# Two graph-attention layers on one core: 303 of 3232 row gathers are made during the edge softmaxes, parked in DRAM and loaded back plainly in the gather stages

## The chip, the cores and the metric

One NeuronCore of a Trainium2 chip. The metric is the device time of one execution of the whole program, in microseconds (us); lower is better. The engines are TensorE (PE), VectorE (DVE), ScalarE (ACT), GpSimd (POOL) and SyncE (SP); DMAs are issued from the queues of SP, ACT and POOL. Three runs of the kernel before took 6257.98, 6261.07 and 6265.99 us.

## The reference

A graph block over 6250 nodes with 256 features and 200000 edges sorted by their destination: layer norm; two graph-attention layers (2 heads of 128, then 1 head of 256); beside them a polynomial attention over the nodes; then a mixture of 8 experts. One attention layer is:

```python
z = (x @ W).reshape(num_nodes, heads, d)
e = el[src] + er[dst]
e = jnp.where(e > 0, e, NEG_SLOPE * e)
m = jax.ops.segment_max(e, dst, num_segments=num_nodes)
ex = jnp.exp(e - m[dst])
s = jax.ops.segment_sum(ex, dst, num_segments=num_nodes)
out = jax.ops.segment_sum(z[src] * (ex / s[dst])[:, :, None], dst, num_segments=num_nodes)
```

## The kernel before

**Stages.** They run one after the other, each behind a barrier of all engines: `first_stage` (layer norm, z of layer one into the DRAM table `ztab`, index tables), `edge_softmax` "a", `gather_and_sum`, `second_projection` (z of layer two into `ztab`), `edge_softmax` "b", `gather_and_mix`, `divide_and_add`, `experts`.

**Steps.** The edges are cut into 1612 steps of at most 128 edges, each inside one block of 128 destinations. A gather stage works through TURNS = 101 turns of RING = 16 steps: 49 tiles of 32 steps (`TOK`, `ROUND`), in which the polynomial attention of 128 nodes is woven in between the steps, then 3 turns of tail. Each step takes the rows z[src] of its 128 edges, 128 x 256 float32 = 128 KB.

**One step of a gather stage, by engine.** POOL issues an indirect DMA that gathers the 128 rows from `ztab` into ring buffer `G[n % 16]` (`gather_rows`, L879 to L908; the issue is L891; a copy of 32 steps' indices, L882, once a tile). Ahead of slots 0 and 8 it waits until ACT has scaled all eight steps that held the slots before (`s_gs`). ACT scales the rows by the softmax weight into `GS` (L979 in stage a, two operations; L1283 in stage b, one). PE multiplies by a one-hot matrix into one of NB banks of PSUM, 3 in stage a and 2 in b (L1025, L1351). DVE adds the bank to the block's slice of the accumulator `acc` (L1118, L1427), and once in 8 steps builds the one-hots of the next 8 (`match_half`, L875).

**The woven work of stage a** is tied to places in the tile: DVE makes a head's key features after steps 1, 5, 9 and so on (L1132, shown as L158), PE sums them after steps 3, 7, 11 (L1035), does 16 small side sums after step 6 (L1043), transposes after 9, projects after 14 and 17; ACT copies the transpose after its step 12 (L994) and so waits there for PE's step 9. DVE and PE work in order, so each place is a point at which one can wait for the other. SP loads a tile of x (L956) and stores a tile of queries (L958). Stage b is alike, with PE's query transposes and ACT's copies of them (L1303) spread over the tile, and three SP DMAs a tile (L1257, L1261, L1263).

**`edge_softmax`, first block (L615 to L748).** 101 units of 16 steps pick the term el[src] of every edge by matmul. Per unit, SP broadcasts 4 KB of indices to 128 partitions (512 KB, L658) into one of SLOTS = 4 buffers; ACT's queue loads two rows of 4 KB into `far` (L634), each when PE is done with the unit four before; DVE compares (`pick`, L727) and reduces (L732, the last five L744); PE has 64 matmuls (L676, L679). POOL issues 50 indirect DMAs that scatter er (L619) and one gather (L623), then nothing; the wait for POOL's and SP's DMAs and a barrier end the block. A second block (scans on DVE, exponentials on ACT) ends the stage. Neither block touches `acc` (128 partitions x 50 x 258 float32), which is cleared at the start of each gather stage (L1102, L1386).

Of the kernel before, what the change touches and what calls it, by code (L numbers as in the profile page):

```python
# [12 lines left out]
P = 128  # L13
# [569 lines left out]

def edge_softmax(nc, sb, pb, sem, gated, ident, iota, elr, er_col, D, T, H, L):

    ctx = ExitStack()
    with ctx:
# [8 lines left out]
        with c1:  # L596
# [13 lines left out]
                "l_dve", "l_pick", "l_mm", "l_read", "l_er", "l_init", "l_table", "l_er_loaded", "l_far_rows", "l_push_ready")  # L610
            s_ones, = S("l_ones")
            s_lo, s_far = [S(*[f"{name}{n}" for n in range(SLOTS)]) for name in ("l_lo", "l_far")]
            rounds = (UNITS - 2) // SLOTS
            left = UNITS - rounds * SLOTS
            with nc.Block() as block:  # L615
                @block.gpsimd
                def _(pool):
                    for k in range(NT):
                        pool.indirect_dma_start(er_dram, bass.IndirectOffsetOnAxis(ap=T["first_edge"][:, k:k + 1], axis=0),  # L619
                                                elr[:, k, er_col:er_col + H], None, bounds_check=P * COLS - 1,  # L620
                                                oob_is_err=False).then_inc(s_er, 16)
                    pool.wait_ge(s_tab, 16)
                    pool.indirect_dma_start(init[:, :], None, D["terms"], bass.IndirectOffsetOnAxis(  # L623
                        ap=T["first_dst"][:, 0:1], axis=0)).then_inc(s_init, 16)
                    pool.wait_ge(s_er, NT * 16)
                    pool.wait_ge(s_init, 16)

                @block.scalar
                def _(act):
                    def load_far(first, n, r):  # L630
                        gated(act, "act", s_mm, first + (n + 1))
                        for a in range(2):
                            row = D["far"][a][bass.ds(first * (UA * P) + n * UA * P, UA * P)]
                            act.dma_start(far[64 + 32 * a:65 + 32 * a, r, :], row.rearrange("(a e) -> a e", a=1)).then_inc(s_far[r], 16)  # L634
# [3 lines left out]
                    with act.Fori(0, rounds) as i:  # L638
                        for r in range(SLOTS):
                            load_far(i * SLOTS, r, r)  # L640
                    for r in range(left):
                        act.wait_ge(s_mm, rounds * SLOTS + r + 1)
                        for a in range(2):
                            row = D["far"][a][(rounds * SLOTS + r) * UA * P:(rounds * SLOTS + r + 1) * UA * P]
                            act.dma_start(far[64 + 32 * a:65 + 32 * a, r % SLOTS, :], row.rearrange("(a e) -> a e", a=1)).then_inc(s_far[r % SLOTS], 16)
                    act.wait_ge(s_tab, 16)
# [263 lines left out]

def gather_and_sum(nc, sb, pb, sem, gated, ident, iota, ztab, qtab, xtab, mix, keep, acc, T):

    ctx = ExitStack()
    with ctx:
# [35 lines left out]
        with nc.Block() as block:  # L950
            @block.sync
            def _(sp):
                sp.dma_start(xk[:, :], xtab[0:P, :]).then_inc(s_xl, 16)
                with sp.Fori(0, TOK) as i:
# [255 lines left out]

def gather_and_mix(nc, sb, pb, sem, gated, ident, iota, ztab, qtab, xtab, mix, acc, T):

# [4 lines left out]
    with ctx:  # L1217
        sem = ctx.enter_context(phase_semaphores(nc))
        t = lambda name, shape, dt=F32: sb("w_" + name, shape, dt, at=ctx)
        H = 1  # L1220
        NB = 2
# [25 lines left out]
        with nc.Block() as block:  # L1247
            @block.sync
            def _(sp):
# [3 lines left out]
                sp.dma_start(q[:, :], qtab[0:P, :]).then_inc(s_ql, 16)  # L1253
                with sp.Fori(0, TOK) as i:
# [335 lines left out]
def attention_layers(nc, sb, pb, sem, dram, gated, ident, iota, acc, elr, ztab, qtab, xtab, mix, x, src, dst, W1, al1, ar1, b1, b2, W2, al2, ar2,  # L1590
                     Wqkv, bqkv, Wproj, bproj, temp):
    ctx = ExitStack()
    with ctx:
        sem = ctx.enter_context(phase_semaphores(nc))
        t = lambda name, shape, dt=F32: sb(name, shape, dt, at=ctx)
        D = {"src_lo": dram("src_lo_d", (P * COLS,), BF16), "far": [dram(f"far{n}", (P * COLS,), BF16) for n in range(2)],
             "er1": dram("er1", (P * COLS, 1), F32),
# [15 lines left out]
        with keys:  # L1613
# [310 lines left out]
```

## Time and profile before

| | us |
|---|---|
| median of 3 runs (lowest, highest) | 6261.07 (6257.98, 6265.99) |
| the profiled execution's own time | 6261.69 |
| its span, first to last instruction | 6260.0 |
| edge softmax a, first and second block | 184 to 506, 506 to 588 |
| gather stage a | 588 to 2650 |
| edge softmax b, first and second block | 2762 to 2983, 2983 to 3027 |
| gather stage b | 3027 to 5065 |
| experts | 5098 to 6260 |

Busy shares of the span: PE 81%, DVE 58%, ACT 44%, POOL 53%; mean granted TensorE clock 0.936 of full. How to read it: the shares are averages over stages with different limits, so the profile is read stage by stage. Times in the trace are us from the start of the span.

### The profile page before, as it was taken

The numbers are of one execution on the slowest core, as the hardware profiler recorded it, in microseconds if no ns is written. First come the engines' busy times: TensorE is split into PE (matmuls) and PEld (weight loads), VectorE is DVE, ScalarE is ACT, GpSimd is POOL, SyncE is SP. The second block draws the span as 40 slices with busy tenths as digits, with TensorE's granted clock in tenths as the row PEclk, the third lists the DMA queues.
The fourth block names the chain that finished last, engine by engine and source line by source line (L and its number), as shares of the span: only waits on it lengthen the run. The fifth ranks groups of instructions, "written<-read, shape, count | busy, mean of one in ns | idle before, by whom it ended". The sixth has DMA issues, their size and how long they took to land. (4 is left out here: it accounts for less than half of the span.)

```text
span 6260.0 us, 140135 instructions
## 1 busy us (share of the span) xinstructions
PE 5067.6 (81%) x33230; PEld 3614.6 (58%) x33230; DVE 3659.9 (58%) x7385; ACT 2773.9 (44%) x6841; POOL 3297.1 (53%) x3539
## 2 busy tenths in 40 slices
PE   5794777887877788769588888888888859999999
PEld 3693443444433444348466666656666638888888
DVE  5787777767677666658665556666565552222222
ACT  4001455555555555420355555555555523333333
POOL 5401777777777777620477777777777720000000
PEclk9896999999999999989799999999999969999999
DMA  6551333333333333348233333333333340000000
GB/s 214 142 181 60 110 110 110 110 109 111 111 110 111 111 110 109 98 106 280 80 115 114 114 114 114 115 114 114 114 115 114 114 118 6 6 5 7 5 7 6
DMA packets 292027, 627.86 MB, mean 100 GB/s; under 512 B 80837, under 2 KB 159427, under 8 KB 291848
## 3 DMA queue, kind: packets, MB, share of 16 engines
q0 software_dynamic: 160832, 428.90, 23.9%
q1 hardware_dynamic: 116820, 195.26, 9.5%
q10 hardware_dynamic: 14328, 3.14, 0.7%
q8 instruction: 21, 0.34, 0.0%
q14 instruction: 26, 0.21, 0.0%
HBM read 582.16 MB, written 44.88 MB: 100 GB/s over the span
## 5 line engine op out<-in xcount | busy, mean ns | idle before, releaser
L891 POOL DMA_INDIRECT g_row<-ztab,g_idx x1616 | 1544.1, 955 | 488.1 <-issue 432.5
L891 POOL DMA_INDIRECT w_row<-ztab,w_idx x1616 | 1532.5, 948 | 486.5 <-issue 427.1
L1351 PE MATMUL w_ps<-w_scaled,w_onehot 128*128 128x257 f32 x3232 | 1123.5, 439 | 355.7 <-ACT w_scaled L1283 244.1
L979 ACT ACTIVATE g_scaled<-g_row,ex 128x128 f32<-128x128 f32 x3232 | 1081.0, 393 | 643.1 <-DMA g_row<-ztab,g_idx 607.5
L1025 PE MATMUL g_ps<-g_scaled,g_onehot 128*128 128x258 f32 x3232 | 1017.6, 427 | 224.5 <-ACT g_scaled L979 103.0
L1283 ACT ACTIVATE w_scaled<-w_row,ex 128x256 f32<-128x256 f32 x1616 | 812.2, 508 | 870.1 <-DMA w_row<-ztab,w_idx 865.5
L1427 DVE TENSOR_TENSOR acc<-acc,w_ps 128x257 f32 x1616 | 681.5, 422 | 763.7 <-PE w_ps L1351 682.3
L1025 PEld LDWEIGHTS g_ps<-g_scaled,g_onehot 128*128 128x128 f32 x3232 | 591.5, 203 | 798.0 <-ACT g_scaled L979 466.7
L1118 DVE TENSOR_TENSOR acc<-acc,g_ps 128x258 f32 x1616 | 683.0, 423 | 565.1 <-PE g_ps L1025 378.8
L1351 PEld LDWEIGHTS w_ps<-w_scaled,w_onehot 128*128 128x128 f32 x3232 | 530.3, 202 | 679.4 <-ACT w_scaled L1283 539.5
L1722 DVE SCALAR_TENSOR_TENSOR acc<-f_pY,f_wt,acc 128x256 f32 (+1 forms) x400 | 175.2, 479 | 842.8 <-PE f_pY L1857 842.8
L1785 ACT ACTIVATE f_h<-f_pH,f_add,f_mul 128x256 f32<-128x256 f32 x800 | 408.5, 561 | 560.5 <-PE f_pH L1836 560.5
L1035 PE MATMUL g_pK<-g_KF,g_vpad 128*33 128x512 f32 (+2 forms) x800 | 458.6, 658 | 206.5 <-DVE g_KF L158 204.2
L1338 PEld LDWEIGHTS w_qY<-KVS,w_QT 128*128 128x128 f32 x3136 | 397.4, 191 | 25.8 <-ACT w_QT L1303 13.1
L1338 PE MATMUL w_qY<-KVS,w_QT 128*128 128x33 f32 x3136 | 385.5, 267 | 0.0
L1836 PE MATMUL f_pH<-f_h,f_w 128*128 128x256 f32 x1600 | 381.8, 381 | 0.5
L1836 PE MATMUL f_pH<-f_xT,f_w 128*128 128x256 f32 x1600 | 379.9, 380 | 0.9 <-ACT f_xT L1791 0.9
L1857 PE MATMUL f_pY<-f_wo,f_h 128*128 128x256 f32 x1600 | 380.5, 381 | 0.0
L1836 PEld LDWEIGHTS f_pH<-f_xT,f_w 128*128 128x128 f32 x1600 | 304.9, 191 | 42.9 <-issue 1.3
L1857 PEld LDWEIGHTS f_pY<-f_wo,f_h 128*128 128x128 f32 x1600 | 300.0, 190 | 47.1 <-issue 8.3
L1836 PEld LDWEIGHTS f_pH<-f_h,f_w 128*128 128x128 f32 x1600 | 300.1, 190 | 45.5 <-issue 6.7
L1324 PE MATMUL w_qT<-ident,w_QF 128*128 128x128 f32 x1764 | 284.5, 287 | 9.9 <-DVE w_QF L158 9.7
(432 smaller groups left out, 6365.8 us busy)
## 6 DMA issues: line engine op xcount, KB each, us to landing
l_loa<-src_lo_d SPq DMA_DIRECT2D x101, 512.0 KB
l_lob<-src_lo_d SPq DMA_DIRECT2D x101, 512.0 KB
g_row<-ztab,g_idx POOLq DMA_INDIRECT x1616
w_row<-ztab,w_idx POOLq DMA_INDIRECT x1616
xtab<-acc SPq DMA_DIRECT2D x1, 6400.0 KB, 22.3
ztab<-zs SPq DMA_DIRECT2D x50, 128.0 KB
g_x<-xtab SPq DMA_DIRECT2D x50, 128.0 KB
ztab<-z_zs SPq DMA_DIRECT2D x50, 128.0 KB
```

The source lines that it names most:

```text
L891: pool.indirect_dma_start(G[n][:, :], None, ztab, bass.IndirectOffsetOnAxis(ap=idx[:, slot, first + n:first + n + 1], axis=0)).then_inc(s_ ...
L979: ins = act.activation(GS[:, m, h * w:h * w + w], G[m][:, h * w:h * w + w], ACT.Copy, scale=T["ex"][:, bass.ds(at + n, 1), h])
L1025: pe.matmul(ps[n % NB][:, :], OH[:, m, :], GS[:, m, :], start=True, stop=True).then_inc(s_mm, 1)
L1035: pe.matmul(pK[h % BANKS][0:rows, :], values, KF[:, h % KEPT * MAIN:(h % KEPT + 1) * MAIN], start=False, stop=False, skip_group_check=True ...
L1118: dve.tensor_tensor(to, to, ps[n % NB][:, :], ALU.add).then_inc(s_add, 1)
L1283: act.activation(GS[:, m, 0:C], G[m][:, :], ACT.Copy, scale=T["ex"][:, bass.ds(at + n, 1), 0]).then_inc(s_gs, 1)
L1338: mm = pe.matmul(flat[:, h * V1:(h + nh) * V1], QT[:, g % 3, c % 4, :], rhs, start=False, stop=c == CH - 1, skip_group_check=True)
L1351: pe.matmul(ps[n % NB][:, :], OH[:, m, :], GS[:, m, :], start=True, stop=True).then_inc(s_mm, 1)
L1427: dve.tensor_tensor(to, to, ps[n % NB][:, :], ALU.add).then_inc(s_add, 1)
L1785: ins = act.activation(h[:, e % 2, c, :], p[e % 2][:, c, :], ACT.Relu, bias=add[:, layer, k:k + 1], scale=mul[:, layer, k:k + 1])
L1836: mm = pe.matmul(p[e % 2][:, m, :], w[:, e, c, m * P:m * P + P], h_of(c), start=c == 0, stop=c == 1)
L1857: mm = pe.matmul(pY[e % 2][:, u, :], h2[:, e % 2, c, u * P:u * P + P], wo[:, e, c, :], start=c == 0, stop=c == 1)
```

## The change

The rows of some steps are gathered ahead. During the first block of each softmax, after its 50 scatters, POOL gathers the rows of the steps in ring slots 7 and 15 (stage a: 2 of 16, 202 steps) or slot 15 (stage b: 1 of 16, 101 steps) into `acc`, in chunks of 8 steps over 6 places. ACT's queue stores each chunk (1 MB) to a DRAM table. In the gather stages POOL leaves these steps out, and SP loads each of them as a plain 128 KB DMA into the same ring buffer, with the same semaphore. The loops of ACT in the softmax are unrolled. The diff, cut to its core:

```diff
+CHUNK = 8
+CHUNKS = 6
+AHEAD = {"a": ((7, 15), 29, 27), "b": ((15,), 41, 40)}
+
+def staged_steps(L):
+    return [t * 16 + n for t in range(TURNS) for n in AHEAD[L][0]]
@@ edge_softmax, gpsimd, after the 50 scatters
+                    for k, chunk in enumerate(chunks):
+                        if k >= CHUNKS:
+                            pool.wait_ge(s_away[k % CHUNKS], k // CHUNKS * 16)
+                        for j, at in enumerate(chunk):
+                            pool.indirect_dma_start(acc[:, k % CHUNKS * CHUNK + j, 0:C], None, ztab, bass.IndirectOffsetOnAxis(
+                                ap=T["src_of"][:, at:at + 1], axis=0)).then_inc(s_ahead[k % CHUNKS], 16)
                     pool.wait_ge(s_tab, 16)
                     pool.indirect_dma_start(init[:, :], None, D["terms"], bass.IndirectOffsetOnAxis(
@@ edge_softmax, scalar
+                    def load_far(u):
+                        act.wait_ge(s_mm, u + 1)
                         for a in range(2):
...
+                    def store_rows(k):
+                        size, at = len(chunks[k]), k % CHUNKS * CHUNK
+                        act.wait_ge(s_ahead[k % CHUNKS], (k // CHUNKS * CHUNK + size) * 16)
+                        act.dma_start(D["rows" + L][k * CHUNK * P:(k * CHUNK + size) * P, :].rearrange("(j p) c -> p j c", p=P),
+                                      acc[:, at:at + size, 0:C]).then_inc(s_away[k % CHUNKS], 16)
...
+                    away = {begin + pace * k // 8: k for k in range(len(chunks))}
+                    for u in range(UNITS):
+                        load_far(u)
+                        if u in away:
+                            store_rows(away[u])
+                    for u, k in away.items():
+                        if u >= UNITS:
+                            store_rows(k)
+                    for n in range(CHUNKS):
+                        act.wait_ge(s_away[n], (len(chunks) - n + CHUNKS - 1) // CHUNKS * 16)
@@ gather_rows
-            pool.indirect_dma_start(G[n][:, :], None, ztab, bass.IndirectOffsetOnAxis(
-                ap=idx[:, slot, first + n:first + n + 1], axis=0)).then_inc(s_row[n], 16)
+            if n not in AHEAD[L][0]:
+                pool.indirect_dma_start(G[n][:, :], None, ztab, bass.IndirectOffsetOnAxis(
+                    ap=idx[:, slot, first + n:first + n + 1], axis=0)).then_inc(s_row[n], 16)
@@ new
+def load_rows(sp, gated, rows, G, s_gs, s_row, i, n, L):
+    places = AHEAD[L][0]
+    each = 2 * len(places)
+    at = bass.ds(i * (each * P) + (n // RING * len(places) + places.index(n % RING)) * P, P)
+    gated(sp, "sp", s_gs, i * ROUND + (n + 1))
+    sp.dma_start(G[n % RING][:, :], rows[at, :]).then_inc(s_row[n % RING], 16)
@@ gather_and_sum, sync, tile i
                     sp.wait_ge(s_xs, i + 1)
                     sp.dma_start(xk[:, :], xtab[bass.ds(i * P + P, P), :]).then_inc(s_xl, 16)
+                    for n in (23, 31):
+                        load(i, n)
+                    for n in (7, 15):
+                        load(i + 1, n)
                     sp.wait_ge(s_qn, i + 1)
                     sp.dma_start(qtab[bass.ds(i * P, P), :], qn[:, :]).then_inc(s_qs, 16)
@@ gather_and_mix, sync, tile i
                     sp.dma_start(xt[:, :], xtab[bass.ds(i * P, P), :]).then_inc(s_xl, 16)
+                    load(i, 31)
                     sp.wait_ge(s_f16, i + 2)
                     sp.wait_ge(s_l, i + 1)
                     sp.dma_start(q[:, :], qtab[bass.ds(i * P + P, P), :]).then_inc(s_ql, 16)
+                    load(i + 1, 15)
                     sp.wait_ge(s_res, i + 2)
                     sp.dma_start(xtab[bass.ds(i * P, P), :], res[:, :]).then_inc(s_st, 16)
```

Ahead of the loops SP loads slots 7 and 15 (stage b: 15) of the first turn, and behind them those of the last two turns. Each load waits by `s_gs` for ACT's scaling of the step that held the slot before.

## Rows read from the trace of the kernel before

**Rows 1.** The page's costliest groups, POOL's gathers of stages a and b.

```profile
L891 POOL DMA_INDIRECT g_row<-ztab,g_idx x1616 | 1544.1, 955 | 488.1 <-issue 432.5
L891 POOL DMA_INDIRECT w_row<-ztab,w_idx x1616 | 1532.5, 948 | 486.5 <-issue 427.1
```

**Rows 2.** Windows: length, busy us of PE, PEld, DVE, ACT, POOL; clock, DMA share, GB/s.

```profile
16.00:20.00 4.00, 0.00 (x0) 0.00 (x0) 4.00 (x4) 0.00 (x0) 0.00 (x0) 1.00 1.09 350
33.00:40.00 7.00, 0.00 (x0) 0.00 (x0) 5.74 (x16) 0.00 (x0) 0.08 (x1) 1.00 1.02 423
...
300.00:350.00 50.00, 49.92 (x1095) 49.19 (x1093) 42.55 (x35) 0.00 (x0) 0.00 (x0) 1.00 0.56 183
589.00:2650.00 2061.00, 1623.55 (x5344) 839.91 (x5344) 1448.04 (x3292) 1128.60 (x3381) 1556.41 (x1666) 0.94 0.38 109
...
2860.00:2900.00 40.00, 37.13 (x1369) 35.95 (x1366) 35.42 (x44) 0.00 (x0) 0.00 (x0) 1.00 0.82 280
3195.00:5003.00 1808.00, 1496.42 (x8102) 1108.94 (x8101) 1084.97 (x2206) 979.21 (x2022) 1375.57 (x1486) 0.96 0.39 114
```

**Rows 3.** Timeline of DVE in stage a: the one-hots that open tiles 1, 2, 4, 5, 10, 48.

```profile
648.66 1.22 DVE L875 TENSOR_TENSOR g_onehot<-g_numbers,dst_of 128x1024 f32<-128x1024 f32 x1 [0.69 <-DVE g_numbers L1174]
...
689.91 1.23 DVE L875 TENSOR_TENSOR g_onehot<-g_numbers,dst_of 128x1024 f32<-128x1024 f32 x1 [0.64 <-DVE g_numbers L1174]
...
771.23 1.22 DVE L875 TENSOR_TENSOR g_onehot<-g_numbers,dst_of 128x1024 f32<-128x1024 f32 x1 [0.62 <-DVE g_numbers L1174]
...
809.62 1.22 DVE L875 TENSOR_TENSOR g_onehot<-g_numbers,dst_of 128x1024 f32<-128x1024 f32 x1 [0.62 <-DVE g_numbers L1174]
...
1006.59 1.22 DVE L875 TENSOR_TENSOR g_onehot<-g_numbers,dst_of 128x1024 f32<-128x1024 f32 x1 [0.62 <-DVE g_numbers L1174]
...
2549.37 1.22 DVE L875 TENSOR_TENSOR g_onehot<-g_numbers,dst_of 128x1024 f32<-128x1024 f32 x1 [0.62 <-DVE g_numbers L1174]
```

**Rows 4.** Timeline of PE and ACT in stage a: key sums in tiles 4 and 5; ACT's transpose copy.

```profile
775.41 1.02 PE L1035 MATMUL g_pK<-g_KF,g_vpad 128*33 128x512 f32 x2 [1.57 <-DVE g_KF L158]
...
813.81 1.82 PE L1035 MATMUL g_pK<-g_KF,g_vpad 128*33 128x512 f32 x2 [1.58 <-DVE g_KF L158]
...
703.16 0.37 ACT L994 COPY g_xT<-g_pQ 128x256 f32<-128x256 f32 x1 [9.29 <-PE g_pQ L1065]
```

**Rows 5.** Timeline of DVE in stage b: the one-hots that open tiles 1, 4 and the tail.

```profile
3082.06 1.22 DVE L875 TENSOR_TENSOR w_onehot<-w_numbers,dst_of 128x1024 f32<-128x1024 f32 x1 [0.22 <-PE w_ps L1351]
...
3195.27 1.22 DVE L875 TENSOR_TENSOR w_onehot<-w_numbers,dst_of 128x1024 f32<-128x1024 f32 x1 [0.18 <-issue]
...
5003.09 1.23 DVE L875 TENSOR_TENSOR w_onehot<-w_numbers,dst_of 128x1024 f32<-128x1024 f32 x1
```

**Rows 6.** Softmax a: POOL's last DMA, its scatters from 205 to 253 us, DVE's last reduction.

```profile
252.72 0.99 POOL L623 DMA_INDIRECT l_inita<-terms,first_dst  x1 [0.30 <-issue]
...
L619 POOL DMA_INDIRECT er<-elr,first_edge x35 | 38.0, 1087 | 10.7 <-issue 10.7
...
503.75 1.82 DVE L744 TENSOR_REDUCE l_vala<-l_b0a 128x32 f32<-128x1600 f32 x1 [1.06 <-PE l_b0a L679]
```

**Rows 7.** Softmax b, timeline: DVE's first comparison, POOL's last DMA, DVE's last reduction.

```profile
2781.30 0.75 DVE L727 TENSOR_SCALAR l_pickb<-l_lob,l_ownb 128x2048 bf16<-128x2048 bf16 x1 [10.97 <-DMA l_lob<-src_lo_d]
...
2830.20 1.35 POOL L623 DMA_INDIRECT l_initb<-terms,first_dst  x1 [0.30 <-issue]
...
2981.61 0.99 DVE L744 TENSOR_REDUCE l_valb<-l_b0b 128x16 f32<-128x800 f32 x1 [0.63 <-PE l_b0b L679]
```

**Rows 8.** The view of DMA issues: count, KB each, median us from issue to landing.

```profile
xtab<-acc SPq DMA_DIRECT2D x1, 6400.0 KB, 22.3
...
w_x<-xtab SPq DMA_DIRECT2D x49, 128.0 KB, 2.4
```

More of the change, by code:

```diff
@@ L581, in _, with edge_softmax @@
                     act.copy(to, pW[:, :, :]).then_inc(s_wc, 1)
-def edge_softmax(nc, sb, pb, sem, gated, ident, iota, elr, er_col, D, T, H, L):
+def edge_softmax(nc, sb, pb, sem, gated, ident, iota, elr, er_col, D, T, H, L, acc, ztab):
     ctx = ExitStack()
@@ L611, in edge_softmax @@
             s_ones, = S("l_ones")
+            s_ahead, s_away = [S(*[f"l_{name}{n}" for n in range(CHUNKS)]) for name in ("ahead", "away")]
+            steps = staged_steps(L)
+            chunks = [steps[k:k + CHUNK] for k in range(0, len(steps), CHUNK)]
+            _, begin, pace = AHEAD[L]
             s_lo, s_far = [S(*[f"{name}{n}" for n in range(SLOTS)]) for name in ("l_lo", "l_far")]
@@ L637, in _ @@
                     act.wait_ge(s_rows, 1)
[L638 to L645, printed above, removed]
+                    away = {begin + pace * k // 8: k for k in range(len(chunks))}
@@ L952, in _, with load, tile @@
             def _(sp):
-                sp.dma_start(xk[:, :], xtab[0:P, :]).then_inc(s_xl, 16)
-                with sp.Fori(0, TOK) as i:
+                def load(i, n):
+                    load_rows(sp, gated, rows, G, s_gs, s_row, i, n, L)
+                def tile(i):
                     sp.wait_ge(s_xs, i + 1)
                     sp.dma_start(xk[:, :], xtab[bass.ds(i * P + P, P), :]).then_inc(s_xl, 16)
+                    for n in (23, 31):
+                        load(i, n)
+                    for n in (7, 15):
+                        load(i + 1, n)
                     sp.wait_ge(s_qn, i + 1)
                     sp.dma_start(qtab[bass.ds(i * P, P), :], qn[:, :]).then_inc(s_qs, 16)
+                sp.dma_start(xk[:, :], xtab[0:P, :]).then_inc(s_xl, 16)
+                for n in (7, 15):
+                    load(0, n)
+                with sp.Fori(0, TOK) as i:
+                    tile(i)
+                for t in range(1, TAIL):
+                    for n in (7, 15):
+                        load(TOK, t * RING + n)
                 sp.wait_ge(s_xl, 16 + TOK * 16)
@@ L1208, in _, with gather_and_mix @@
                         add_rows(i * RING + TOK * ROUND, n)
-def gather_and_mix(nc, sb, pb, sem, gated, ident, iota, ztab, qtab, xtab, mix, acc, T):
+def gather_and_mix(nc, sb, pb, sem, gated, ident, iota, rows, ztab, qtab, xtab, mix, acc, T):
     ctx = ExitStack()
@@ L1253, in _, with load, tile @@
                 sp.dma_start(q[:, :], qtab[0:P, :]).then_inc(s_ql, 16)
-                with sp.Fori(0, TOK) as i:
+                def load(i, n):
+                    load_rows(sp, gated, rows, G, s_gs, s_row, i, n, L)
+                def tile(i):
                     sp.wait_ge(s_res, i + 1)
                     sp.dma_start(xt[:, :], xtab[bass.ds(i * P, P), :]).then_inc(s_xl, 16)
+                    load(i, 31)
                     sp.wait_ge(s_f16, i + 2)
@@ L1261, in _ @@
                     sp.dma_start(q[:, :], qtab[bass.ds(i * P + P, P), :]).then_inc(s_ql, 16)
+                    load(i + 1, 15)
                     sp.wait_ge(s_res, i + 2)
                     sp.dma_start(xtab[bass.ds(i * P, P), :], res[:, :]).then_inc(s_st, 16)
+                load(0, 15)
+                with sp.Fori(0, TOK) as i:
+                    tile(i)
+                for t in range(1, TAIL):
+                    load(TOK, t * RING + 15)
                 sp.wait_ge(s_st, 16 + TOK * 16)
@@ L1595, in attention_layers @@
         t = lambda name, shape, dt=F32: sb(name, shape, dt, at=ctx)
-        D = {"src_lo": dram("src_lo_d", (P * COLS,), BF16), "far": [dram(f"far{n}", (P * COLS,), BF16) for n in range(2)],
+        D = {"rowsa": dram("rows_a", (len(staged_steps("a")) * P, C), F32), "rowsb": dram("rows_b", (len(staged_steps("b")) * P, C), F32),
+             "src_lo": dram("src_lo_d", (P * COLS,), BF16), "far": [dram(f"far{n}", (P * COLS,), BF16) for n in range(2)],
              "er1": dram("er1", (P * COLS, 1), F32),
```

24 lines of the change are left out of this document (11 added, 13 removed).

## The prediction

> **What bounds the kernel now.** I read by stage: groups of the page, then windows, then timelines.
>
> The two gather stages are 4100 us of the 6260. In the page's groups a gather occupies POOL for (1544.1 + 488.1) / 1616 = 1.26 us in stage a and 1.25 us in b [rows 1]; nearly all of the idle part is issue, so POOL works without a pause and looks like the bound of both. The windows show the others less busy: PE 79%, DVE 70%, ACT 55% in a; 83%, 60%, 54% in b [rows 2].
>
> Whether POOL is the bound is read from the tile period, 32 steps from one opening one-hot to another. POOL alone needs 32 x 1.25 + 0.4 (index copy) = 40.4 us. In b it fits: tiles 4 to 48 take (5003.09 - 3195.27) / 45 = 40.17 us. But tiles 1 to 3 take 37.74 [rows 5]: there POOL had filled the ring while DVE cleared the accumulator, and what is seen is the pace of DVE, PE and ACT. So in b 2.4 us a tile are there to be had.
>
> In a it does not fit. Tiles 1 to 47 average (2549.37 - 648.66) / 47 = 40.44 us. Tiles 1 to 9, also just behind the clearing, average (1006.59 - 648.66) / 9 = 39.77, and tile 1 takes 41.25, though rows were ready: ACT stood 9.29 us at its transpose copy for PE's step 9 [rows 3, 4]. Tile 4 takes 38.39 us. So the chain of DVE and PE alone, each in order and waiting for the other at the features and key sums (1.57 us before the first key sum of every tile [rows 4]), takes 38.4 us, and up to 41.2. What differs is the clock: the same two matmul records last 1.02 us in tile 4 and 1.82 in tile 5 [rows 4], nearly the ratio of 2.4 and 1.2 GHz; the mean granted clock of the stage is 0.94 [rows 2], that is, some 12% of it at the lower level. POOL's 40.4 lies inside the chain's own 38.4 to 41.2.
>
> The softmaxes' first blocks: a is bound by PE (49.9 of 50 us busy) with 183 GB/s of DMA; b by DVE and PE in turn (35.4 and 37.1 of 40) with 280 GB/s, DMA share 0.82 [rows 2]. POOL is free from 252.7 and 2830.2 on; the blocks' work ends at 505.6 and 2982.6 [rows 6, 7].
>
> **The change part by part.**
>
> *Gather b, POOL relieved of 101 gathers.* A tile keeps 30 gathers: 40.17 - 2 x 1.25 = 37.7 us, and the chain's 37.7 lies right there; two equal paces coupled by a ring lose a little, so 38.0. Saved: (40.17 - 38.0) x 45 = 98 us. Tiles 0 to 3 save nothing. The tail is paced by POOL to its end: 3 x 1.25 = 4 us. Sum 102; bounds 85 (38.35 a tile) and 118 (chain 37.64).
>
> *Gather a, POOL relieved of 202.* POOL would need 28 x 1.25 + 0.4 = 35.4 us; the chain decides. The nearest rows are tiles 1 to 9: 39.77, three of them at 41.2 and six alternating 38.4 and 40.05, 39.2 on average. Only the starved tiles between can fall away, and I expect mostly the alternating pattern: 39.4. Saved: (40.44 - 39.4) x 49 = 51 us. Bounds: 38.4 throughout, 100 saved; 41.2 throughout, 37 lost.
>
> *SP's loads.* 202 and 101 issues; SP otherwise has two or three DMAs a tile, and a 128 KB load lands in 2.4 us [rows 8]. Each is released when ACT has scaled the step 16 before, about 19 us before its row is wanted. In SP's order the store of queries stands behind slot 15's load (ACT is ahead of DVE there), the result's store in b behind ACT's last step of the tile, the next x behind s_xs as before: nothing late. Nothing added; at worst a tile's last load slips by one SP wait of a few us, still inside 19.
>
> *Softmax a, POOL.* 202 gathers now stand ahead of the initial gather. The nearest row is the scatter beside DVE's comparisons: 1087 ns, with 10.7/35 = 0.31 idle, 1.39 us [rows 6]; an undisturbed one takes 0.98, so contention is 0.11, and a gather is 0.945 + 0.30 + 0.11 = 1.35. From 252.7 to 505.6 that is 187 gathers; 15 more at 1.25, the initial one 1.3: POOL ends at 525.6. The last two rows must land, be stored and land: some 3.5 us (2.4 for 128 KB [rows 8]). The block ends at about 529 in place of 505.6: **+24**. Bounds: 1.25 each, +8; 1.40 with slow stores, +40. The scans wait behind the barrier for it.
>
> *Softmax a, DMA.* Wanted: 183 + 97 (128 KB / 1.35) + 105 (stores, 1 MB in 3.4 units) = 385 GB/s. Seen in this trace: 350 GB/s for loads and 423 where stores and loads mix [rows 2]; I take 375. The units then stretch some 3%, 6 us, hidden behind POOL's overhang, which is the cover.
>
> *Softmax b.* POOL: 101 x 1.35 = 136 us from 2830, done at 2966, before 2982. DMA is another matter. From unit 41 on a unit wants 0.52 MB of indices, 0.21 of stores (1 MB in 5 units), 0.17 of gathers: 0.91 MB, and a unit lasts 1.88 us (44 DVE instructions, two a unit, in 40 us is 1.82 [rows 2]). At 375 GB/s it needs 2.43 us: 60 x 0.55 = **+32**. Bounds: 423 GB/s 2.15, +16, and below that +5 if gathers are mostly done earlier; 350 GB/s 2.60, +43; +60 if the queues also disturb each other.
> The page "DMA: Bandwidth & Descriptors" of the Trainium skill, section "Where 436 GB/s comes from", says that HBM to SBUF transfers are held to about 358 GB/s a core; by that unit b would need 2.54 us and the block +40. The 423 GB/s of 33 to 40 us [rows 2] speaks against it as a ceiling for mixed traffic.
>
> *ACT.* Its loops are unrolled and it computes nothing in this block; 39 store issues and waits. Behind a store wait only the next two far rows, wanted four units later (11.8 us in a, 7.5 in b). Covered in a; in b a 1 MB store at a third of the bandwidth takes 8 us, so a little of it is inside the +32.
>
> *Clearing `acc`, barriers, experts.* As before: the clearing stands behind the barrier already.
>
> **Sum:** -102 - 51 + 24 + 32 = -97. The profiled execution's own 6261.7 becomes 6165; the runs' median is 6261.1, 0.6 below it, so 6164.
>
> **The rivals.**
>
> *A. POOL is the bound of both stages.* For it: POOL never pauses, ACT waits for rows in nearly every step. Against: tile 1's 41.25 with rows ready. It would give 303 x 1.25 = 379 less, +56: 5938. Chance 0.07.
>
> *B. Gather a gains nothing, since the lower clock stays.* Tiles near 41.2: +37 in place of -51, total 6252; at 40.4, 6215. For it: runs of tiles at 41.2 exist both with and without rows ready. Against: six tiles of 39.2. Chance 0.14.
> The page "TensorE: Matmul & The Clock Gate" of the Trainium skill, section "A second HAM failure mode: psum-queue depth-cycling", lays such oscillation to short idles between groups of matmuls that cycle through banks; by that rule a better feed would not end it. Tile 1 agrees.
>
> *C. The stores choke the far rows (slower).* 38 stores of 1 MB share ACT's queue with rows that PE waits for. If each stalls the units by more than 4.0 us (153 gained / 38), the change loses. For it: the far rows have only 7.5 us in b, and 6400 KB took 22.3 us once [rows 8], 3.5 for 1 MB, three times that in a crowd. Against: 11.8 us of lead in a, where 26 of them are. At 5.5 us each: 6262 - 153 + 209 = 6318. Chance 0.06.
>
> *D. The rows loaded by SP come late*, so that each of 303 waits costs about 1 us: gather a as now, b only half, 6265. Nothing but SP's order speaks for it. Chance 0.04.
>
> **How the numbers follow.** My case has 0.69; its own range, from the bounds, is 6090 to 6230. Adding B's upper part gives 6090 to 6240 for 8 in 10. About 0.2% (12.5 us) is what a measurement of this kernel can tell from no change. Faster by more: my case, A and most of B, 0.88. Within: the end of B and part of D, 0.06. Slower: C and the rest of D, 0.06.
>
> **What would show it.** Gather b's tiles at 37.7 to 38.3. Gather a's tiles between 38.4 and 41.2 with POOL now pausing at its gates; tiles near 36 would prove A. Softmax a's last DVE reduction near 511 and POOL's last gather near 526; softmax b's last reduction near 3015 less the shift, with comparisons waiting for indices. Reductions later than that by 4 us a store would be C. I am wrong if gather a moves by more than 100 us, or if a softmax grows by more than 60.

## The result, and the profile after

Four runs of the changed kernel took 6207.08 to 6236.22 us, median 6219.48; the kernel before took 6261.38. The ratio is 0.9934, 95% interval 0.991 to 0.9959: 42 us faster (26 to 56). 97 were predicted. The profiled execution took 6236.2, the slowest of the four; its span is 6234.5, 25.5 less than before.

POOL's groups on the page of the changed kernel (what was L891 is now L920; L640 is new):

```profile
L920 POOL DMA_INDIRECT w_row<-ztab,w_idx x1515 | 1434.4, 947 | 461.0 <-issue 425.6
L920 POOL DMA_INDIRECT g_row<-ztab,g_idx x1414 | 1347.3, 953 | 457.4 <-issue 433.4
...
L640 POOL DMA_INDIRECT acc<-ztab,src_of x303 | 313.5, 1035 | 117.9 <-issue 91.1
```

The 303 gathers have moved, and POOL's count fell by 202 and 101 as the change says. The windows of the changed kernel answer to [rows 2] (length, busy us of PE, PEld, DVE, ACT, POOL; clock, DMA share, GB/s):

```profile
300.00:350.00 50.00, 44.75 (x972) 43.87 (x973) 37.39 (x31) 0.00 (x0) 38.73 (x38) 1.00 1.03 366
2850.00:2890.00 40.00, 33.02 (x1189) 31.39 (x1190) 31.45 (x37) 0.00 (x0) 30.91 (x30) 1.00 0.95 333
2890.00:2960.00 70.00, 41.30 (x1369) 39.70 (x1366) 35.50 (x43) 0.00 (x0) 50.87 (x50) 0.80 0.87 308
625.00:2665.00 2040.00, 1600.99 (x5331) 844.03 (x5332) 1434.38 (x3282) 1026.79 (x3381) 1357.49 (x1464) 0.94 0.38 110
3148.00:4953.00 1805.00, 1515.81 (x8647) 1190.88 (x8645) 1159.88 (x2354) 974.01 (x2161) 1368.56 (x1484) 0.97 0.42 122
```

In softmax a the DMA engines are now full, and PE is busy 44.8 of 50 us where it was 49.9 [rows 2]. In softmax b PE's busy share falls from 0.93 to 0.59 between 2890 and 2960 us. Gather a's clock is still 0.94. The third one-hot of a tile is its mark here, as the opening one was in [rows 3, 5]; these are the marks of the first tile and of the 49th, of either stage:

```profile
655.46 1.21 DVE L903 TENSOR_TENSOR g_onehot<-g_numbers,dst_of 128x1024 f32<-128x1024 f32 x1
...
2580.00 1.21 DVE L903 TENSOR_TENSOR g_onehot<-g_numbers,dst_of 128x1024 f32<-128x1024 f32 x1
...
3148.41 1.22 DVE L903 TENSOR_TENSOR w_onehot<-w_numbers,dst_of 128x1024 f32<-128x1024 f32 x1
...
4952.88 1.22 DVE L903 TENSOR_TENSOR w_onehot<-w_numbers,dst_of 128x1024 f32<-128x1024 f32 x1
```

Both pairs span 48 tiles: (2580.00 - 655.46) / 48 = 40.09 us in a, (4952.88 - 3148.41) / 48 = 37.59 in b. From first one-hot to last, gather a went from 2036.0 to 2022.2 us (-14) and gather b from 2010.4 to 1888.3 (-122). Gather a's first one-hot comes 35.5 us later (softmax a; 2.7 of them lie ahead of its first comparison, at 207.0 for 204.3, where the kernels are alike), and what lies between the gather stages, softmax b in it, grew from 397.7 to 470.9 (+73). The four sum to -28, the span's -25.5 but for some 2 us elsewhere. So gather b gave more than was forecast, gather a less, and **softmax b cost more than twice its term**.

How the softmaxes end, in the changed kernel's timeline (POOL's last gathers, DVE's last reductions), against [rows 6, 7]:

```profile
524.25 0.95 POOL L640 DMA_INDIRECT acc<-ztab,src_of  x1 [0.30 <-issue]
525.50 1.13 POOL L643 DMA_INDIRECT l_inita<-terms,first_dst  x1 [0.30 <-issue]
...
536.53 1.82 DVE L772 TENSOR_REDUCE l_vala<-l_b0a 128x32 f32<-128x1600 f32 x1 [4.92 <-PE l_b0a L707]
...
3010.58 1.12 POOL L640 DMA_INDIRECT acc<-ztab,src_of  x1 [0.30 <-issue]
3012.00 0.95 POOL L643 DMA_INDIRECT l_initb<-terms,first_dst  x1 [0.30 <-issue]
...
3076.39 0.99 DVE L772 TENSOR_REDUCE l_valb<-l_b0b 128x16 f32<-128x800 f32 x1 [0.76 <-PE l_b0b L707]
```

POOL ends in a where it was computed, 525.5 for 525.6; but the units end at 536.5 and not at 511. In b, POOL was to be done long before the units, and is, though it is slow. What PE waited for in softmax b is in its groups from 2780 to 3080 us (idle before, and by whom ended), for its two banks, first of the changed kernel, then of the kernel before (2760 to 2990):

```profile
L704 PE MATMUL l_b0b<-l_pushb,l_farb 128*128 128x50 bf16 x816 | 94.9, 189 | 86.8 <-DMA l_farb<-far 74.5 <-DVE l_pickb L755 8.3 <-issue 2.8
...
L704 PE MATMUL l_b1b<-l_pushb,l_farb 128*128 128x50 bf16 x800 | 91.0, 187 | 20.1 <-DMA l_farb<-far 12.3 <-DVE l_pickb L755 3.3 <-issue 2.8
```

```profile
L676 PE MATMUL l_b0b<-l_pushb,l_farb 128*128 128x50 bf16 x816 | 89.6, 185 | 39.7 <-DMA l_farb<-far 28.0 <-DVE l_pickb L727 11.1 <-issue 0.4
```

The waits for `far` rows went from 28.0 us (25.3 of it the start of the block) to 74.5 + 12.3 = 86.8 over the two banks (28.5 of it the start). Four of 9.8 to 11.9 us, 43.5 together, make most of the rest, as PE's and POOL's timelines of the changed kernel show:

```profile
2909.47 0.22 PE L704 MATMUL l_b0b<-l_pushb,l_farb 128*128 128x50 bf16 x1 [11.87 <-DMA l_farb<-far]
...
2942.98 0.22 PE L704 MATMUL l_b0b<-l_pushb,l_farb 128*128 128x50 bf16 x1 [11.87 <-DMA l_farb<-far]
...
2974.27 0.22 PE L704 MATMUL l_b0b<-l_pushb,l_farb 128*128 128x50 bf16 x1 [9.80 <-DMA l_farb<-far]
```

```profile
2941.89 0.94 POOL L640 DMA_INDIRECT acc<-ztab,src_of  x1 [4.22 <-DMA rows_b<-acc]
...
2973.66 0.94 POOL L640 DMA_INDIRECT acc<-ztab,src_of  x1 [11.08 <-DMA rows_b<-acc]
```

A store (`rows_b<-acc`) lands, POOL is released, and 1.1 or 0.6 us later PE gets the two 4 KB rows that stood behind that store in ScalarE's queue. PE also comes back at the lower clock after each of these waits: 0.80 in the window, where it had been 1.00.

### The profile page after: what moved, and what is told of

It is laid out like the page before. It is cut to its first block and busy times, and to the rows that moved or that the text cites. A ratio compares the mean times of both kernels' runs of the same rounds, so it can differ in the third digit from the quotient of the medians.

```text
span 6234.5 us, 140610 instructions
## 1 busy us (share of the span) xinstructions
PE 4983.7 (80%) x33230; PEld 3639.0 (58%) x33230; DVE 3656.7 (59%) x7385; ACT 2604.3 (42%) x6841; POOL 3313.6 (53%) x3539
## 5 line engine op out<-in xcount | busy, mean ns | idle before, releaser
L920 POOL DMA_INDIRECT w_row<-ztab,w_idx x1515 | 1434.4, 947 | 461.0 <-issue 425.6
L920 POOL DMA_INDIRECT g_row<-ztab,g_idx x1414 | 1347.3, 953 | 457.4 <-issue 433.4
L1415 PE MATMUL w_ps<-w_scaled,w_onehot 128*128 128x257 f32 x3232 | 1057.4, 424 | 318.6 <-DVE acc L1491 195.3
L1078 PE MATMUL g_ps<-g_scaled,g_onehot 128*128 128x258 f32 x3232 | 995.8, 424 | 194.9 <-DVE acc L1171 129.6
L1032 ACT ACTIVATE g_scaled<-g_row,ex 128x128 f32<-128x128 f32 x3232 | 983.1, 389 | 134.5 <-DMA g_row<-ztab,g_idx 85.1
L1347 ACT ACTIVATE w_scaled<-w_row,ex 128x256 f32<-128x256 f32 x1616 | 739.9, 504 | 205.7 <-DMA w_row<-ztab,w_idx 199.7
L1367 ACT COPY w_QT<-w_qT 128x512 f32<-128x512 f32 x441 | 257.6, 584 | 476.8 <-PE w_qT L1388 474.8
L640 POOL DMA_INDIRECT acc<-ztab,src_of x303 | 313.5, 1035 | 117.9 <-issue 91.1
```

The lines of the kernel that those rows point to most:

```text
L1032: ins = act.activation(GS[:, m, h * w:h * w + w], G[m][:, h * w:h * w + w], ACT.Copy, scale=T["ex"][:, bass.ds(at + n, 1), h])
L1078: pe.matmul(ps[n % NB][:, :], OH[:, m, :], GS[:, m, :], start=True, stop=True).then_inc(s_mm, 1)
L1347: act.activation(GS[:, m, 0:C], G[m][:, :], ACT.Copy, scale=T["ex"][:, bass.ds(at + n, 1), 0]).then_inc(s_gs, 1)
L1415: pe.matmul(ps[n % NB][:, :], OH[:, m, :], GS[:, m, :], start=True, stop=True).then_inc(s_mm, 1)
```

## The experiments

Every ratio is to the kernel before on the same chip. Stage times are of each kernel's profiled execution, read from DVE's timeline: "softmax" from the first to the last reduction of its first block, "gather" from first to last one-hot, "tile" the mean of gather a's first 47 tiles. The kernels of e4, e5 and f1 to f4 sum rows other than those that the edges name, so they are for timing only. A stage time is of one execution: where the code of a stage is the same, softmax b differs by up to 10 us (259.5 to 269.8), gather a with slots 7 and 15 relieved by 30 (1992.4 to 2022.2), gather b by 5.

| kernel | ratio (95%) | softmax a | gather a | tile a | softmax b | gather b |
|---|---|---|---|---|---|---|
| before | 1 | 293.0 | 2036.0 | 40.45 | 195.4 | 2010.4 |
| changed | 0.9934 (0.9910, 0.9959) | 322.2 | 2022.2 | 40.07 | 265.5 | 1888.3 |
| e1 stage b's part only | 0.9916 (0.9902, 0.9929) | 292.6 | 2030.1 | 40.24 | 269.2 | 1886.7 |
| e2 stage a's part only | 1.0004 (0.9995, 1.0013) | 323.8 | 1992.4 | 39.52 | 189.2 | 2009.1 |
| e3 stores of 128 KB | 0.9892 (0.9877, 0.9907) | 318.5 | 2005.6 | 39.80 | 245.2 | 1891.0 |
| e4 no stores | 0.9836 (0.9823, 0.9850) | 294.2 | 2006.4 | 39.73 | 211.8 | 1887.3 |
| e5 e1 + 8 of 16 slots plain in a | 0.9936 (0.9919, 0.9952) | 292.5 | 2041.4 | 40.53 | 260.4 | 1888.1 |
| e6 e1 + stores of 128 KB | 0.9887 (0.9871, 0.9904) | 292.9 | 2036.7 | 40.40 | 244.8 | 1889.5 |
| e7 e6 + two idle matmuls | 0.9868 (0.9852, 0.9885) | 292.6 | 2021.6 | 40.06 | 243.9 | 1886.2 |
| e8 e6 + three idle matmuls | 0.9865 (0.9849, 0.9882) | 292.1 | 2018.6 | 40.05 | 239.1 | 1888.1 |
| e9 changed + two idle matmuls | 0.9914 (0.9900, 0.9927) | 322.0 | 1989.6 | 39.41 | 259.5 | 1890.5 |
| e10 e9 + stores of 128 KB | 0.9879 (0.9864, 0.9894) | 323.0 | 1991.4 | 39.48 | 239.6 | 1886.7 |
| e11 e10, stores b from unit 33 | 0.9883 (0.9867, 0.9898) | 319.3 | 1991.4 | 39.42 | 245.6 | 1888.4 |
| f1 e1 + 2 of 16 slots plain in a | 0.9892 (0.9875, 0.9908) | 292.9 | 2001.8 | 39.61 | 267.4 | 1886.2 |
| f2 e1 + 4 of 16 | 0.9903 (0.9882, 0.9924) | 292.8 | 2012.1 | 39.88 | 264.8 | 1886.8 |
| f3 e1 + 8 of 16 again | 0.9921 (0.9905, 0.9938) | 292.6 | 2047.0 | 40.62 | 264.2 | 1891.4 |
| f4 f3 + two idle matmuls | 0.9837 (0.9820, 0.9853) | 292.8 | 1982.1 | 39.27 | 269.8 | 1890.8 |

### One stage's part alone (e1, e2)

```diff
-AHEAD = {"a": ((7, 15), 29, 27), "b": ((15,), 41, 40)}
+AHEAD = {"a": ((), 29, 27), "b": ((15,), 41, 40)}
```

and for e2 the empty tuple in "b"; `load_rows` returns at once for a slot that is not listed.

> Stage a is left as in the kernel before (no rows gathered ahead, POOL gathers all 16 slots); stage b keeps the whole change. In the profile of the changed kernel stage b's gathers took 122 us less (2010.4 to 1888.3 from the first one-hot to the last) and what lies between gather a's last one-hot and gather b's first took 73 us more (397.7 to 470.9). If the two stages do not touch each other the time is 6261 - 122 + 73 = 6212, 0.9922 of the kernel before. If stage a's part was worth what the prediction gave it (-51 + 24 = -27) this kernel is 27 us slower than the changed one; if it is worth what the profiled execution shows (-14 + 35 = +21) it is up to 21 us faster.

> Stage b is left as in the kernel before; stage a keeps the change. Theory (gather a is bound by the chain of DVE and PE, whose tiles take 38.4, 40.05 or 41.2 us whatever POOL does, so that only a few us are won, and softmax a is lengthened by 35 us): 6261 + 35 - 14 to -30, so 6266 to 6282, slower than before by 0.1 to 0.3%. Rival (my predicted term of -51 holds in the median and the profiled execution was a slow one): 6234 to 6245.

Stage b's part gives all of the gain: 0.9916 of 6250.6 is 53 us less, -124 in gather b and +72 between the stages (469.5 for 397.7). Stage a's part is worth nothing that can be measured (1.0004 in eleven runs, +2.5 us, 6 either way). Its profiled execution was the fastest of the eleven; even there, where gather a was 44 us shorter, softmax a takes 31 of them back. The 6266 to 6282 expected for e2 (1.0008 to 1.0034 of 6261) was a little too bleak, as it took gather a's size from the changed kernel's profiled execution, the slowest of its four.

### What the stores cost (e3, e4)

e3 cuts the stores; bytes, order and the 1 KB a partition of each step stay:

```diff
-                    def store_rows(k):
-                        size, at = len(chunks[k]), k % CHUNKS * CHUNK
-                        act.wait_ge(s_ahead[k % CHUNKS], (k // CHUNKS * CHUNK + size) * 16)
-                        act.dma_start(D["rows" + L][k * CHUNK * P:(k * CHUNK + size) * P, :].rearrange("(j p) c -> p j c", p=P),
-                                      acc[:, at:at + size, 0:C]).then_inc(s_away[k % CHUNKS], 16)
+                    def store_rows(s):
+                        k, j = s // CHUNK, s % CHUNK
+                        if j == 0:
+                            act.wait_ge(s_ahead[k % CHUNKS], (k // CHUNKS * CHUNK + len(chunks[k])) * 16)
+                        act.dma_start(D["rows" + L][s * P:(s + 1) * P, :],
+                                      acc[:, k % CHUNKS * CHUNK + j, 0:C]).then_inc(s_away[k % CHUNKS], 16)
...
+                        away.setdefault(min(begin + pace * s // 64, UNITS - 1), []).append(s)
```

> The same rows and bytes, but each store of 1 MB is cut into eight of 128 KB, issued one to three behind each unit's far rows, in both stages. Theory 1 (in stage b PE stands for the far rows, which wait in ScalarE's queue behind a 1 MB store of small descriptors; PE's waits for far rows in softmax b are 87 us against 28 before): the waits of 10 to 12 us go, softmax b is 40 to 55 us shorter than in the changed kernel, softmax a changes by less than 5: 6165 to 6180. Theory 2 (the DMA engines are full, and units stretch by their bytes, the term of my prediction): nothing changes, 6210 to 6225.

e4 leaves `store_rows` and its waits out, and SP loads tile i's rows of `ztab`:

```diff
-    at = bass.ds(i * (each * P) + (n // RING * len(places) + places.index(n % RING)) * P, P)
+    at = bass.ds(i * P, P)
```

> The stores are left out, and SP loads rows of the z table in place of the rows gathered ahead, so the sums of the output are of other rows; POOL's gathers, SP's loads and all the rest stay. Softmax a: POOL's gathers end at about 525 as before; if full DMA engines made the last reduction come at 536 in place of 511, it comes at 510 to 515 here and the block is bound by POOL, 528, 8 us less. Softmax b: theory 1 (stores block far rows) and theory 2 (bytes) both give some 55 to 65 us less here; if it stays within 20 us of the changed kernel, POOL's gathers themselves are what costs. Total 6145 to 6160.

Softmax b splits into three terms of like size. POOL's gathers alone: 211.8 - 195.4 = **+16** (23 against e2, whose softmax b is that of before and took 189.2; so each term is good to some 7 us). The stores' bytes, in small pieces: 245.2 - 211.8 = **+33**. Their being in pieces of 1 MB: 265.5 - 245.2 = **+20**. The last holds in every kernel of the table: 259.5 to 269.8 with 1 MB, 239.1 to 245.6 with 128 KB. So both theories of e3's text were half right, and its 6165 to 6180 (0.985 to 0.987 of 6261) was missed: the large stores were 20 of the 70 us, not 40 to 55. In e3 no wait for `far` rows behind the start is longer than 5.0 us. By itself e3 would not tell the place behind a store in the queue from large stores that crowd the engines; that PE's waits ended 0.6 to 1.1 us behind a store's landing speaks for the queue. PE's groups in e3's softmax b (2755 to 3040 us):

```profile
L704 PE MATMUL l_b0b<-l_pushb,l_farb 128*128 128x50 bf16 x816 | 96.1, 190 | 59.8 <-DMA l_farb<-far 44.9 <-DVE l_pickb L755 9.6 <-DVE l_valb L760 2.8
```

The 74.5 us have become 44.9 (86.8 over the two banks have become 58.2). The rest is the engines' fullness, seen in the windows of e3 (softmax a; softmax b twice) and e4:

```profile
260.00:500.00 240.00, 223.53 (x4813) 218.77 (x4810) 188.56 (x151) 0.00 (x0) 185.72 (x179) 0.99 0.98 347
2850.00:2890.00 40.00, 28.01 (x958) 26.53 (x958) 25.05 (x30) 0.00 (x0) 31.16 (x30) 0.91 0.99 355
2890.00:2960.00 70.00, 49.42 (x1610) 47.40 (x1605) 42.41 (x51) 0.00 (x0) 48.73 (x48) 0.85 0.95 341
```

```profile
260.00:500.00 240.00, 238.71 (x5221) 235.49 (x5219) 204.96 (x164) 0.00 (x0) 186.07 (x178) 1.00 0.84 279
2850.00:2890.00 40.00, 33.34 (x1191) 31.29 (x1187) 31.87 (x38) 0.00 (x0) 31.23 (x29) 1.00 0.98 349
```

Full engines move 341 to 355 GB/s of this mixture, and e4 is there in softmax b without any store. 101 stores of 131 KB at 0.35 MB/us are 38 us; 33 were measured. The stores cost their bytes where nothing is left to hide them.

In softmax a (share 0.56 before in 50 us of it [rows 2]) gathers alone fit: e4's units end at 503.8 us, where those of before do and not at the 510 to 515 of the forecast, and POOL's last gather decides, as its timeline shows:

```profile
523.36 0.94 POOL L643 DMA_INDIRECT l_inita<-terms,first_dst  x1 [0.30 <-issue]
```

Gather a begins 24 us later than before there (631.4 for 607.5), the predicted term to the microsecond. With the stores it is 35.5 in the changed kernel and 32 in e2 and e3: units and stores together need more than the engines have, and the units end at 528 to 537. The whole of e4, 6148.8 us, is inside its 6145 to 6160.

### Is POOL the bound of gather a? (e5, f1 to f3)

```diff
+PLAIN = {"a": tuple(range(1, 16, 2)), "b": (15,)}
...
-            if n not in AHEAD[L][0]:
+            if n not in PLAIN[L]:
...
-                    for n in (23, 31):
+                    for n in range(17, 32, 2):
                         load(i, n)
-                    for n in (7, 15):
+                    for n in range(1, 16, 2):
                         load(i + 1, n)
```

The loads of stage a read tile i's rows of `ztab`, as in e4; nothing is gathered ahead for stage a. f1 and f2 list slots 7 and 15, and 3, 7, 11 and 15.

> Gather a alone is relieved far more: POOL gathers only the even slots (8 of 16), SP loads plain rows of the z table into the odd ones (not the rows that the edges name, so the sums are of other rows); nothing is gathered ahead in softmax a, stage b is as in the changed kernel. Compare with the kernel that has only stage b's part (0.9916 of before, 6197). Theory (the chain of DVE and PE sets the tile, POOL's share is already slack at 2 of 16): the tiles still take 38.4, 40.05 or 41.2 us, mean 39.4 to 40.1 as in the four kernels that have slots 7 and 15 relieved, so gather a is 5 to 40 us shorter than with POOL doing all: 6160 to 6195. Rival (POOL is the bound, its 2 of 16 simply gave too little): tiles near 36, a further 150 us or more: under 6050.

> Gather a relieved of slots 7 and 15 (2 of 16) by plain loads of rows of the z table (not the edges' rows, so the sums are of other rows), nothing gathered ahead in softmax a; stage b as changed. Against the kernel with stage b's part alone (0.9916) the difference is gather a's relief by itself. Theory: some 28 us (the mean of four relieved gather stages, 2006.7, against three unrelieved ones, 2034.3), so ratio 0.987, tiles 39.4 to 40.1. Rival: the full 51 us that I predicted, ratio 0.983.

> As the run before, with slots 3, 7, 11 and 15 (4 of 16). If POOL is out of the way at 2 of 16 already, the same within 10 us as with two. If deeper relief brings more stretches at the lower clock (the run with 8 of 16 had tiles of 40.53 and 263 us at the lower clock, where stages with 2 of 16 had 39.5 to 40.1 and 157 to 236), it lies between: tiles near 40.0, 5 to 20 us slower than with two. If POOL still mattered, faster than with two.

> The kernel with 8 of 16 slots plain once more, beside the two above on one chip. If its 40.53 us a tile was chance or the chip, it comes out as the run with two (39.4 to 40.1); if depth does it, 40.3 to 40.8 again and 20 to 40 us slower than with two.

POOL is not the bound of a relieved tile. With half its gathers gone it is busy 767 of 2047 us, and the stage is as long as the unrelieved one, or longer; e5 took 6214 us where 6160 to 6195 were expected. Nor do SP's loads come late in POOL's place: from 650 to 2600 us ACT's scaling waits 593.2 us for rows in the kernel before, 74.5 in the changed one and 1.2 in f3. ACT's group, before and in f3:

```profile
L979 ACT ACTIVATE g_scaled<-g_row,ex 128x128 f32<-128x128 f32 x3083 | 1034.3, 393 | 608.5 <-DMA g_row<-ztab,g_idx 593.2 <-issue 6.4 <-PE g_ps L1025 5.5
```

```profile
L1033 ACT ACTIVATE g_scaled<-g_row,ex 128x128 f32<-128x128 f32 x3078 | 918.1, 391 | 24.0 <-PE g_ps L1079 16.7 <-DMA g_row<-ztab,g_idx 1.2
```

The windows, gather a of f3, then of f1:

```profile
606.00:2653.10 2047.10, 1616.32 (x5326) 850.14 (x5326) 1424.90 (x3274) 998.87 (x3352) 766.56 (x846) 0.93 0.36 108
```

```profile
607.30:2609.10 2001.80, 1572.48 (x5326) 827.28 (x5326) 1418.45 (x3275) 1016.93 (x3352) 1348.96 (x1450) 0.96 0.38 111
```

DVE is busy for the same time in both; PE differs by 44 us and the clock is 0.93 against 0.96. In all relieved stages nearly every tile is one of three, 38.4, 40.05 or 41.2 us (38.6, 40.2 and 41.2 with 8 slots): f1 has 19, 19 and 9 of them, f2 15, 18 and 14, f3 5, 15 and 27. The clock goes with the length, as four tiles on end of the changed kernel show (length, busy us, clock):

```profile
695.77:736.97 41.20, 32.81 (x107) 17.22 (x107) 28.27 (x67) 20.32 (x67) 26.82 (x29) 0.92 0.38 111
736.97:778.27 41.30, 33.70 (x107) 17.94 (x107) 28.29 (x66) 20.32 (x67) 26.91 (x29) 0.88 0.37 108
778.27:816.67 38.40, 29.81 (x107) 15.75 (x107) 28.20 (x67) 20.32 (x67) 25.97 (x28) 1.00 0.37 109
816.67:856.71 40.04, 31.43 (x107) 16.39 (x107) 28.20 (x67) 20.32 (x67) 27.87 (x30) 0.96 0.39 115
```

The work is the same and only PE's time for it changes. So the mean tile is the mix of clock patterns. f1 prices the relief of two slots: from 0.9916 (e1) to 0.9892, 15 us of an expected 28; their intervals overlap. The stages differ by 28 (2001.8 for 2030.1), but f1's profiled execution was its fastest, 15 us under its median, and e1's 7 above. f2 (4 slots) cannot be told from f1: 6195.2 for 6191.8 us in the median. With 8 slots every run of f3 is slower than every run of f1 on the same chip, 25 us in the median: depth did it, not the chip. Why so much slack brings more of the lower clock stays open.

### Can the clock be held? (e6 to e11, f4)

e6 is e1 with e3's stores. e7 adds to it, in gather a:

```diff
                         sum_rows(i * ROUND, i * 2, n, (2, 2, 5)[n] if n < NB else NB)
+                        if n in (2, 3):
+                            pe.matmul(pQ[:, 0:C], ident[:, :], wqkv[:, 0, 0:C], start=True, stop=True)
                         tile_sums(i, n)
```

and e8 the same with `(2, 3, 23)`.

> Only stage b's part of the change, with stores of 128 KB in place of 1 MB. Stage a's part came out at nothing (0.9916 without it, 0.9934 with it), and small stores gave 20 us in softmax b (265.5 to 245.2 from first to last reduction). If the two add up: 6250.6 x 0.9916 - 20 = 6178, 0.988 of before; if the small stores' gain was rather in softmax a or chance, it stays at 0.9916.

> The same kernel with two idle matmuls (identity by 256 columns of a weight, about 0.7 us each, result unused) in each tile of gather a, after steps 2 and 3, where PE stands 1.32 us for a bank and 1.57 us for the first key features. Theory (the tiles of 40.05 and 41.2 differ from those of 38.4 only by stretches at the lower clock that follow PE's idle stretch at the tile's boundary; filling it keeps the upper clock): the tiles go to 38.4 to 38.8, gather a is 40 to 80 us shorter: 6100 to 6140. Rival (the clock goes its own way, or dips are moved and not removed): tiles as before plus 0 to 0.7 us for the added work: 6178 to 6210.

> As the run before with a third idle matmul after step 23, ahead of the key sum for which PE stands 1.78 us. Theory: if the dips at 27 us of the tile, seen in the tiles of 41.2 us, follow that second idle stretch, they go too, and the result is as before or up to 20 us better; rival: no effect on the clock and 0 to 0.3 us more a tile, up to 15 us slower than with two.

e6 came to 0.9887 where 0.988 was expected; in softmax b the 20 us are there (244.8). Gather a's window in e6 and in e7:

```profile
605.90:2642.60 2036.70, 1614.39 (x5326) 846.03 (x5326) 1425.53 (x3274) 1111.52 (x3352) 1545.47 (x1652) 0.93 0.38 109
```

```profile
606.20:2627.90 2021.70, 1629.62 (x5522) 824.58 (x5522) 1436.60 (x3275) 1143.56 (x3349) 1534.26 (x1652) 0.98 0.39 110
```

The idle matmuls did raise the clock, from 0.93 to 0.98, and the stage gained only 15 us: tiles of 41.2 went from 22 to one, but now 37 of 47 take 39.8 to 40.5, POOL's 40 us, 24 of them at the full clock throughout. POOL's pace was hidden behind the clock. The whole, 6174 us, lies between e7's two forecasts (6100 to 6140 and 6178 to 6210). The third one added nothing beyond the intervals. That asked for relief and idle matmuls together:

> The changed kernel with one edit: the two idle matmuls a tile of gather a. In the runs with them the lower clock fell from 270 to 96 us of gather a, and yet the tile stayed at 40.06 us, where POOL still gathers all 16 slots: 32 x 1.25 us. Theory (both hold the tile: the clock's dips of the chain, and behind them POOL; each hides the other's gain): here POOL is relieved as well, so tiles fall to 38.4 to 38.9 and gather a from about 2020 to 1940 to 1965 us; 0.9934 of before less 60 to 80 us: 6150 to 6170 where before is 6258, ratio 0.981 to 0.984. Rival (40 us is the chain's own pace with the upper clock, or the dips come back once POOL's gate no longer spaces the work): tiles 39.8 to 40.1, ratio 0.990 to 0.994.

> The run before with stores of 128 KB. Small stores gave 33 us on the changed kernel (0.9892 against 0.9934, 26 us by ratio) and 18 us on the kernel with stage b's part alone. If they add to the idle matmuls: ratio 0.977 to 0.980, 6115 to 6135.

> The run before, with stage b's stores begun at unit 33 in place of 41 and spread over 66 units in place of 60. If the DMA engines' bytes per unit set the unit where stores run (0.52 + 0.17 + 0.21 MB at some 350 GB/s), the same bytes over more units change the block by less than 5 us, since the engines are full from the gathers' start on; if it is the stores' crowding of the far rows, 5 to 12 us are won.

> 8 of 16 slots plain, and the two idle matmuls a tile. If the idle matmuls keep the upper clock only where POOL paces the tile, the clock dips stay and the tiles are those of the run without them, within 0.3 us; if they help the relieved chain, 38.4 to 39.0 a tile and 50 us or more less.

My theory for e9 fell: 39.41 us a tile, 21 tiles of 38.4 and 19 of 40.05, as in e2 without idle matmuls (20 and 20; its profiled execution was its fastest). Once POOL does not space the tiles, the alternation comes back, 0.96 of the clock. Whether they give such a stage anything is open: e9 to e11 average 1990.8 us with 5 or 6 tiles of 41.2, the five with two slots relieved and no idle matmuls 2005.7 with 7 to 18, but the three ran on another chip than e1 to e4 and f1, and the ratios' intervals overlap (0.9914 and 0.9934). Against the deep relief they clearly help: f4 against f3 on one chip, 1982.1 for 2047.0, no tile of 41.2 where there were 27, ratio 0.9837 for 0.9921, 53 us. Even so half of the tiles take 40. The window of f4's gather a:

```profile
604.60:2586.70 1982.10, 1581.75 (x5522) 846.73 (x5522) 1426.90 (x3274) 997.20 (x3352) 766.49 (x846) 0.97 0.37 112
```

e10 misses its 0.977 to 0.980 for the same reason: 0.9879. e11 moved softmax b by nothing beyond what such kernels differ by (245.6, among 239.1 to 245.6): the bytes count, not where they lie. Among the kernels that compute everything, e7 and e8 are the fastest, 0.9868 and 0.9865: stage b's part alone, small stores, idle matmuls. The idle matmuls' own share of that, against e6, is 12 us in the median: the ratios' intervals overlap, yet every run of e7 is faster than every run of e6 on the same chip.

## Why the prediction missed, step by step

- **Gather b** (38.0 us a tile, -102): mechanism right, a little better: 37.6, -122. The two paces did not hinder each other; the chain alternates between 37.2 and 37.8 where tiles 1 to 3 of before had shown 37.7 [rows 5].
- **Gather a** (39.4 us a tile, -51): that the chain and its clock bind, and not POOL, was right (e5, f3), so rival A is out. The size was off: the four stages with slots 7 and 15 relieved and no idle matmuls average (2022.2 + 1992.4 + 2005.6 + 2006.4) / 4 = 2006.7, the three unrelieved without idle matmuls 2034.3: -28, tiles 39.5 to 40.1; f1 against e1 gave 15 by whole runs. I took the mostly alternating pattern as the rule; it was one of several mixes, with tiles of 41.2 from 7 to 18 of 47. Two readings behind it were off: of tiles 1 to 9 two took 41.2 us, not three, and ACT's 9.29 us is of tile 2 (tile 1 had 8.72). This is rival B in part. That more feed would not end it is what the Trainium skill's "TensorE: Matmul & The Clock Gate", section "A second HAM failure mode: psum-queue depth-cycling", leads to, as the oscillation comes there from short idles between groups of matmuls; by that rule, the trace agrees: f3, fed best, has the clock at 0.93. No run shows which idle stretch brings a given drop.
- **SP's loads:** nothing late, as said; gather b could not run at 37.6 otherwise, and in gather a ACT waits for rows 74.5 us where it had waited 593.2. Rival D is out.
- **Softmax a, POOL** (+24): 525.5 for 525.6, and +24 in e4. **Softmax a, DMA** (375 GB/s, units stretched by 6 us "hidden behind POOL's overhang"): this step failed. The engines were full at 344 to 347 GB/s from 260 to 500 us (changed kernel, e3), the units ended at 536.5, and the cover was gone: +35, or 33 without what lies ahead of the block.
- **Softmax b** (+32): the step that failed most, by 41 us where the whole sum missed by 55. It had the bytes only from unit 41 on, at 375 GB/s; POOL's gathers alone cost 16 before and beside that, since the engines carry 350 and were at 0.82 already. And "a little of it is inside the +32" was 20: the far rows, 7.5 us ahead, stood behind stores of 1 MB for up to 11.9. That is rival C's mechanism with its place, in b alone; I had priced it for all the stores or none. The bound of 60 was passed.
  The ceiling of about 358 GB/s in the Trainium skill's "DMA: Bandwidth & Descriptors", section "Where 436 GB/s comes from", which I set aside for the 423 of seven microseconds, would have given +40. The trace agrees with it within some 7% over windows of 40 us and more: 333 to 366 GB/s wherever the share is 0.95 or more.

Measured in these terms: -122 - 28 + 35 + 73 = -42, the median's -42. That it fits to the microsecond is chance: the -28 is a mean over four kernels and the rest is of one execution. The sum forecast -97, with the right sign, inside the range of 6090 to 6240, and more than twice too large.

## What to carry to other kernels

Moving work into a stage whose own engine is idle is free only if the DMA engines have room there as well: read their share, and take the rate of a long full window, not the best few microseconds, as the ceiling. A large store in the same queue as small rows that the bound engine waits for can hold them back: look at the lead of the rows (7.5 us here, with waits of 9.8 to 11.9). Cutting the stores into pieces cost nothing here and gave back 20 us. Where a stage's tiles come in a few exact lengths that differ by clock stretches, relief of another engine may buy only a change of the mix, so price it by several executions.

## What was not expected of the hardware

Two idle matmuls in a tile of 40 us raised the granted clock of a stage from 0.93 to 0.98, and from 0.93 to 0.97 in another form of it, but did little in a third: 0.96 with them (e9 to e11), 0.94 to 0.96 without. And much slack in the feed did not raise it: 0.93 and 0.94 with 8 slots of 16 relieved (f3, e5), 0.95 with 4, 0.94 to 0.96 with 2, 0.93 to 0.95 with none.
